# Three routings of a four-layer attention and mixture-of-experts kernel, written out and worked in two halves

## The chip, the cores and the metric

The kernel runs on one NeuronCore of one Trainium2 chip. Time is the device time of one execution in microseconds (us); the figure compared is the median over runs. The engines that matter here are TensorE (PE; its weight loads are listed apart as PEld), VectorE (DVE), ScalarE (ACT), GpSimd (POOL) and SyncE (SP), which issues most of the DMAs. Each engine works its own queue strictly in order, and engines wait for each other at semaphores.

## What is computed

Four layers act on x of 32 x 128 tokens with 128 features. Each adds a cross-attention with 16 heads and then a feed-forward stage with a choice of experts. The three stages whose choice is computed here are those of layers 0, 1 and 3 (layer 2 gets its experts as an input). Reduced to the choice:

```python
# layer 0: 8 experts, the best 2; layer 1: 8 experts, the best 1
router_logits = x_flat @ gate_w
router_probs = jax.nn.softmax(router_logits, axis=-1)
expert_idx = jnp.argmax(router_probs, axis=-1)          # layer 1
# layer 3: 64 experts, the best 8, their weights normalised
probs = jax.nn.softmax(logits.astype(jnp.float32), axis=-1)
w, idx = jax.lax.top_k(probs, TOP_K)
w = (w / jnp.sum(w, axis=-1, keepdims=True)).astype(x.dtype)
shared = shared * jax.nn.sigmoid(x @ shared_gate_w)     # one more column of scores
```

The input x of each is the LayerNorm of the residual stream.

## The kernel before

The 4096 tokens are 32 tiles of 128 (`NT`), in 8 groups of 4 (`NG`, `GT`). The residual stream `c.x` stays in SBUF for the whole program. A layer is a list of blocks: `project` and `attend` (attention), then `route` (L686) and the experts: `gated_mlp` in layer 0, `places` and `routed_gelu` in layer 1, `dispatch` and `experts` in layer 3, and `finish` at the very end. Every block ends with a barrier of all engines, so the next block begins only when the last instruction of `route` is done. The order on each engine is the order in which the code writes its instructions; nothing reorders them.

`route` is one function for layers 0, 1 and 3 (`rows` marks layer 1, `big` layer 3). It runs as follows.

- LayerNorm chain (`ln_vector`, `ln_scalar`): a few small DVE instructions and one square root on ScalarE give `c.rstd`, the inverse deviation.
- Per group of four tiles: DVE writes the normalised tiles to `xn` (L760), TensorE transposes them into a PSUM bank (L853), ScalarE copies the bank to `xnT` (L823), TensorE multiplies by the gate weights (L859), ScalarE copies the scores to `logits` (L826). `xn` and `xnT` have two buffers. TensorE works the transposes of a group ahead of the score matmuls of the group before it.
- GpSimd copies what later blocks need: in layers 0 and 3 the transposed rows from `xnT` to `c.xT` (L743), in layer 1 the rows from `xn` to `c.v` (L740). `c.xT` and `c.v` are the same memory. In layer 3 SP also stores the rows to a table in HBM (L727); DVE waits for the store of two groups ago before it writes `xn` again.
- The groups run in hardware loops (`Fori`), two groups a turn, with the first two groups and the last step outside on TensorE and ScalarE (`run_steps`).
- When all 32 tiles have scores, the softmax and the selection run over all tiles at once: maximum (L773), subtraction (L774), the exponential on ScalarE (L836), sum (L777), reciprocal, product (L779). In layers 0 and 1 each expert is then compared with each other one (L786, L788; 15 instructions), the results are summed to a rank (L791), and the gates follow (L792). In layer 3 `max` finds the best eight of each tile (L796, 32 instructions), `match_replace` marks them (L799, 32), and the weights of these are normalised (L801 to L807). Nearly every step waits for the one before it (`link`).
- `load_table` runs a one-element activation, so that the function table of ScalarE is loaded at a chosen place: Exp behind the last copy of scores, Gelu or Silu behind the exponential.

Of the kernel before, what the change touches and what calls it, by code (L numbers as in the profile page):

```python
# [73 lines left out]
def free(n):  # L74
    return n + 1
# [610 lines left out]
def route(nc, c, layer, experts, top, loads):  # L686
# [6 lines left out]
    (xn_ready, xt_psum, xt_ready, xt_kept, log_psum, log_ready, soft, exp_ready, gate_ready, gate_in) = semaphores(  # L693
        nc, c, pre, "xn xtp xt keep lp log soft exp shared gate")
    loaded, = semaphores(nc, c, pre, "loaded")
    table_out = semaphores(nc, c, pre, "out0 out1")
    E = loads[0][0].shape[-1]
    gate = loads[0][0]
    big, rows = layer == 3, layer == 1
    xt_bank, log_bank = [c.bank[n] for n in (0, 1)], [c.bank[n] for n in (2, 3)]  # L700
    with ExitStack() as own, nc.Block() as block:
        xn, xnT, logits, mx, tot = scratch(nc, own, pre, dict(
            xn=([P, 2, GT, P], F32), xnT=([P, 2, GN], F32), logits=([P, NT, E], F32), mx=([P, NT], F32),
            tot=([P, NT], F32)))
        if not big:
            above, rank = scratch(nc, own, pre, dict(
                above=([P, NT, experts, experts], F32), rank=([P, NT, experts], F32)))
        else:
            top8, rest = scratch(nc, own, pre, dict(top8=([P, NT, 8], F32), rest=([P, NT, experts], F32)))
        scores = logits[:, :, 0:experts]  # L710

        def Group(i, r, lag):
            return Item(i - lag, r, 2, NG)

        @block.sync
        def _(sp):
# [3 lines left out]
            if big:  # L720
                for s in table_out:
                    sp.sem_inc(s, 16)
                with sp.Fori(0, NG // 2) as it:
                    for b in range(2):
                        g = it * 2 + b
                        sp.wait_ge(xn_ready, done(g))
                        sp.dma_start(c.table[bass.ds(g * GN, GN), 0:P].rearrange("(j t) f -> t j f", t=P), xn[:, b]).then_inc(table_out[b], 16)  # L727
                for s in table_out:
                    sp.wait_ge(s, 16 * (NG // 2 + 1))
            sp.wait_ge(loaded, 16 * (len(loads) - 1))  # L730

        @block.gpsimd
        def _(pool):
            pool.sem_inc(xt_kept, 2)
            with pool.Fori(0, NG // 2) as it:
                for b in range(2):
                    g = it * 2 + b
                    if rows:
                        pool.wait_ge(xn_ready, done(g))
                        nc.gpsimd.tensor_copy(c.v[:, bass.ds(g * GT, GT), :], xn[:, b]).then_inc(xt_kept, 1)  # L740
                    else:
                        pool.wait_ge(xt_ready, done(g))
                        nc.gpsimd.tensor_copy(c.xT[:, bass.ds(g * GN, GN)], xnT[:, b, :]).then_inc(xt_kept, 1)  # L743
            pool.wait_ge(xt_kept, done(NG - 1))

        @block.vector
        def _(dve):
            dve.sem_inc(xn_ready, 2)
            ln_vector(nc, c, dve, ln)
            with dve.Fori(0, NG // 2) as it:  # L750
                for b in range(2):
                    g = it * 2 + b
                    dve.wait_ge(xt_psum, free(g))
                    if rows:
                        dve.wait_ge(xt_kept, free(g))
                    if big:
                        dve.wait_ge(table_out[b], it * 16 + 16)
                    for j in range(GT):
                        t = g * GT + j
                        last = nc.vector.tensor_scalar(xn[:, b, j, :], c.x[:, t, :], c.mv[:, t, 0:1],  # L760
                                                       c.rstd[:, bass.ds(t, 1)], ALU.subtract, ALU.mult)
                    last.then_inc(xn_ready, 1)
# [1185 lines left out]
```

## Time and profile before

| | before |
|---|---|
| median of 3 runs | 1535.23 us (1532.59 to 1538.24) |
| the profiled execution | 1530.68 us |
| its span, first to last instruction | 1528.7 us |
| mean granted TensorE clock | 0.846 of full speed |
| busy: PE, DVE, ACT, POOL | 1202.3, 911.8, 603.5, 531.7 us |
| routing of layer 0, first DMA to last DVE instruction | 229.0 to 262.3 us |
| routing of layer 1 | 566.2 to 600.1 us |
| routing of layer 3 | 1262.6 to 1318.8 us |

The times of the profile count from the start of the span. A row of the timeline gives start, duration, engine, line of the code, operation, output and inputs, and in brackets how long the engine was idle before it and what released it; instructions of one line that follow each other are merged into one row, whose duration runs from the first start to the last end. Names carry a prefix: `r_xn` is `xn` of `route`, `p_xn` that of `project`; `v_sb` is the memory of `c.v` and `c.xT`.

### The profile page before, as it was taken

To read this page: it belongs to the slowest core of one execution; us is meant where nothing else is said; L and a number is where in the kernel's file an instruction comes from. 1 tells how busy PE (TensorE), PEld (TensorE's weight loads), DVE (VectorE), ACT (ScalarE), POOL (GpSimd) and SP (SyncE) were. 2 spreads that over 40 slices of the span, in tenths; PEclk is the share of its full clock that TensorE was granted. 3 is DMA by queue.
4 is the path that set the end of the run, shared out by engine and by line. 5 is a ranking of instruction groups with operands and counts; after the bars stand their busy time and mean duration, and the time that the engine had idled before them with its cause. 6 is when DMAs were issued, how large, how long until landed. Compare 5 with 4: busy or idle time off the path is not lost. (4 is left out here: it accounts for less than half of the span.)

```text
span 1528.7 us, 37173 instructions
## 1 busy us (share of the span) xinstructions
PE 1202.3 (79%) x13655; PEld 809.2 (53%) x13655; DVE 911.8 (60%) x2234; ACT 603.5 (39%) x1508; POOL 531.7 (35%) x1037
## 2 busy tenths in 40 slices
PE   2999986998899975399189999966699995385630
PEld 1566655665566654399156656544356655254420
DVE  6577755555768865133564555548668865883325
ACT  1256652222356652266123444431146663052210
POOL 2145512000345510704432334201635521067850
PEclk9899995999899985599688999978889995595555
DMA  5000001900000011223100000010000002412329
GB/s 191 1 4 3 3 3 59 280 1 1 1 2 3 3 59 67 69 78 96 37 1 2 2 3 3 3 56 1 0 2 2 3 2 66 168 54 53 52 36 272
DMA packets 84170, 66.54 MB, mean 44 GB/s; under 512 B 10593, under 2 KB 80033, under 8 KB 82977
## 3 DMA queue, kind: packets, MB, share of 16 engines
q1 hardware_dynamic: 75808, 54.80, 11.7%
q0 software_dynamic: 8192, 9.45, 3.1%
q8 instruction: 111, 1.82, 0.5%
q14 instruction: 59, 0.48, 0.1%
HBM read 39.92 MB, written 24.30 MB: 42 GB/s over the span
## 5 line engine op out<-in xcount | busy, mean ns | idle before, releaser
L482 DVE TENSOR_REDUCE a_m<-psum 128x4 f32<-128x512 f32 x512 | 329.8, 686 | 218.5 <-PE psum L385 92.7
L524 ACT ACTIVATE a_pt<-psum 128x512 f32<-128x512 f32 x512 | 294.2, 601 | 267.2 <-PE psum L413 267.2
L369 PE MATMUL psum<-h_kbd,h_qT 32*128 32x512 f32 x1024 | 322.0, 679 | 23.9 <-PEq L183 21.6
L378 PE MATMUL psum<-h_qbd,h_kT 32*128 32x512 f32 x1024 | 306.7, 654 | 0.0
L569 POOL CAST max_parts<-a_m 128x16 bf16<-128x16 f32 x128 | 25.1, 196 | 365.4 <-DVE a_m L482 365.4
L422 PE MATMUL psum<-a_pt,v_x 128*32 128x128 f32 x4096 | 139.1, 277 | 1.0 <-ACT a_at L552 1.0
L369 PEld LDWEIGHTS psum<-h_kbd,h_qT 32*128 32x128 f32 x1024 | 91.9, 193 | 76.9 <-issue 47.7
L413 PEld LDWEIGHTS psum<-a_mt,minus_sb 32*128 32x128 bf16 x2048 | 86.5, 94 | 84.6 <-issue 69.8
L422 PEld LDWEIGHTS psum<-a_pt,v_x 128*32 128x32 f32 x4096 | 104.6, 110 | 14.8 <-issue 1.8
L413 PE MATMUL psum<-a_mt,minus_sb 32*128 32x128 bf16 x2048 | 109.2, 216 | 0.0
L378 PEld LDWEIGHTS psum<-h_qbd,h_kT 32*128 32x128 f32 x1024 | 86.4, 187 | 2.8 <-issue 1.6
L385 PE MATMUL psum<-mask_sb,ident_rows 32*128 32x512 bf16 x1024 | 82.8, 386 | 0.0
L311 PE MATMUL psum<-ident_sb,p_xn 128*128 128x128 f32 x128 | 21.6, 295 | 73.6 <-DVE p_xn L200 73.6
L1253 ACT ACTIVATE e_h<-psum,e_w 128x128 f32<-128x128 f32 x192 | 54.9, 368 | 29.6 <-PE psum L1224 29.0
L593 POOL TENSOR_SCALAR h_kbd<-h_kT,head_of 128x512 f32<-128x512 f32 x96 | 65.2, 692 | 0.0
L593 POOL TENSOR_SCALAR h_qbd<-h_qT,head_of 128x512 f32<-128x512 f32 x96 | 65.2, 692 | 0.0
L311 PEld LDWEIGHTS psum<-ident_sb,p_xn 128*128 128x128 f32 x128 | 16.4, 150 | 90.7 <-DVE p_xn L200 54.2
L385 PEld LDWEIGHTS psum<-mask_sb,ident_rows 32*128 32x128 bf16 x1024 | 35.7, 95 | 51.0 <-issue 37.8
L546 ACT ACTIVATE a_mt<-psum 128x128 bf16<-128x128 bf16 x128 | 34.7, 271 | 60.9 <-PE psum L446 60.9
L604 POOL TENSOR_TENSOR x_sb<-x_sb,b_rows 128x512 f32<-128x512 f32 x32 | 40.7, 1272 | 46.7 <-SPq L354 46.7
L1187 POOL DMA_INDIRECT v_sb<-slots_y,w_slot x32 | 31.3, 978 | 70.8 <-DMA slots_y<-e_y 61.7
L1676 DVE TENSOR_SCALAR x_ys<-psum,x_rows 64x128 f32<-64x128 f32 x64 | 22.4, 350 | 56.1 <-DMA sum_rows<-x_ys,w_sumidx 44.3
(255 smaller groups left out, 2511.4 us busy)
## 6 DMA issues: line engine op xcount, KB each, us to landing
sum_rows<-zero_row SPq DMA_DIRECT2D x1, 8320.0 KB, 36.4
end_sums<-sum_rows SPq DMA_DIRECT2D x16, 512.0 KB, 7.3
w_up<-in_f_up SPq DMA_DIRECT2D x1, 4096.0 KB, 17.5
slots_x<-zero_row SPq DMA_DIRECT2D x2, 1536.0 KB, 10.2
e_xb<-slots_x SPq DMA_DIRECT2D x48, 64.0 KB, 1.9
slots_y<-e_y SPq DMA_DIRECT2D x48, 64.0 KB
w_w<-in_f_w SPq DMA_DIRECT2D x1, 2064.0 KB, 7.4
x_sb<-in_x SPq DMA_DIRECT2D x4, 512.0 KB, 6.2
```

What stands on the lines that cost most here:

```text
L311: last = nc.tensor.transpose(xt_bank[g % 2][:, j * P:(j + 1) * P], xn[:, g % 2, j, :], c.ident[:])
L369: return nc.tensor.matmul(score_bank[job % 3], c.qT[r, tokens(t)], c.kbd[r, t // GT % 2, :, within(t)], start=True, stop=not masked)
L378: nc.tensor.matmul(turned_bank[job % 3], c.kT[r, tokens(t)], c.qbd[r, t // GT % 2, :, within(t)], start=True, stop=False)
L385: return nc.tensor.matmul(bank, c.ident_rows[r, s, :], c.mask[r, side, s].rearrange("p h k -> p (h k)"), start=False, stop=stop)
L413: last = nc.tensor.matmul(turned_bank[(4 * st + n) % 3][:, j * P:(j + 1) * P], c.minus[r, j, :], mt[r, st % 2, :], start=False, stop=j == 3)
L422: last = nc.tensor.matmul(pv[32 * g:32 * g + 32, f, :], c.vx[:, t % 2, h, :], pt[:, t % 2, h, :], start=odd == 0, stop=odd == 1)
L482: nc.vector.reduce_max(m[:, t % 2, 4 * r:4 * r + 4], score_bank[job % 3].rearrange("p (h k) -> p h k", h=4), AX).then_inc(maxed, 1)
L524: nc.scalar.activation(pt[:, t % 2, 4 * r:4 * r + 4, :].rearrange("p h q -> p (h q)"), turned_bank[job % 3], ACT.Exp, scale=scale).then_in ...
L546: nc.scalar.activation(mt[:, t % 2, :], mt_turned, ACT.Identity).then_inc(mt_ready, 1)
L593: last = nc.gpsimd.tensor_scalar(wide[:, g % 2, j, :], of[:, g * GN:(g + 1) * GN], c.head_of[:, j:j + 1], 1.0, ALU.mult, ALU.mult)
L604: nc.gpsimd.tensor_tensor(c.x[:, part, :], c.x[:, part, :], c.brow[:, 2 * layer + 1:2 * layer + 2, :].to_broadcast([P, GT, P]), ALU.add).t ...
L1253: last = nc.scalar.activation(h[:, b % HB, k * P:(k + 1) * P], h_bank[b % 2][:, k * P:(k + 1) * P], ACT.Gelu, bias=w1[:, b % WB, FF + k:FF ...
```

## The change

Only `route` changes. It does the following.

- The hardware loops are gone; all eight groups are written out on every engine.
- The copies on GpSimd are gone. ScalarE writes the transposed rows straight to `c.xT` in layers 0 and 3, DVE the rows straight to `c.v` in layer 1, and TensorE reads them there.
- `xn` has four buffers (`RING`) instead of two, and the table's stores in layer 3 have four semaphores. In layer 1 there is no `xn` any more.
- In layer 3 ScalarE normalises: DVE computes one small `offset` = −mean x rstd, and ScalarE then runs four Identity activations a group, with `rstd` as scale and `offset` as bias per partition.
- Softmax and selection run in two halves of 16 tiles. The first half needs the scores of groups 0 to 3. Its exponential stands on ScalarE behind the copy of the scores of group 5, the sixth (`EXP_LAG`), that of the second half behind the last copy.
- The table of Exp is loaded behind the square root of the LayerNorm chain, ahead of the first copy. The sigmoid of the shared gate stands behind the second exponential.

```diff
+    RING, HALF, EXP_LAG = 4, NG // 2, 2
...
+        def normal(g):
+            return c.v[:, g * GT:(g + 1) * GT, :] if rows else xn[:, g % RING]
+
+        def turned(g):
+            return xnT[:, g % 2, :] if rows else c.xT[:, g * GN:(g + 1) * GN]
...
+                for g in range(NG):
+                    sp.wait_ge(xn_ready, g + 1)
+                    sp.dma_start(c.table[g * GN:(g + 1) * GN, 0:P].rearrange("(j t) f -> t j f", t=P), normal(g)
+                                 ).then_inc(table_out[g % RING], 16)
...
-        @block.gpsimd
-        def _(pool):
...
             ln_vector(nc, c, dve, ln)
-            with dve.Fori(0, NG // 2) as it:
...
+            if big:
+                nc.vector.scalar_tensor_tensor(offset[:], c.mv[:, :, 0], -1.0, c.rstd[:], ALU.mult, ALU.mult
+                                               ).then_inc(offset_ready, 1)
+            else:
+                for g in range(NG):
+                    if not rows and g >= RING:
+                        dve.wait_ge(xt_psum, g - RING + 1)
                     for j in range(GT):
                         t = g * GT + j
-                        last = nc.vector.tensor_scalar(xn[:, b, j, :], c.x[:, t, :], c.mv[:, t, 0:1],
-                                                       c.rstd[:, bass.ds(t, 1)], ALU.subtract, ALU.mult)
+                        last = nc.vector.tensor_scalar(normal(g)[:, j, :], c.x[:, t, :], c.mv[:, t, 0:1],
+                                                       c.rstd[:, t:t + 1], ALU.subtract, ALU.mult)
                     last.then_inc(xn_ready, 1)
-            dve.wait_ge(log_ready, done(NG - 1))
...
+            for half in range(2):
+                H = NT // 2
+                tiles = slice(half * H, (half + 1) * H)
+                scores, m, total = logits[:, tiles, 0:experts], mx[:, tiles], tot[:, tiles]
+                wide = [P, H, experts]
+                dve.wait_ge(log_ready, (half + 1) * HALF)
+                link(nc.vector.reduce_max(m, scores, AX))
+                nc.vector.tensor_tensor(scores, scores, m.rearrange("p (t a) -> p t a", a=1).to_broadcast(wide),
+                                        ALU.subtract).then_inc(shifted, 1)
+                dve.wait_ge(exp_ready, half + 1)
...
             ln_scalar(nc, c, act, ln)
+            load_table(nc, c, ACT.Exp)
+
+            def normalize(g):
+                if g == 0:
+                    act.wait_ge(offset_ready, 1)
+                if g >= RING:
+                    act.wait_ge(xt_psum, g - RING + 1)
+                    act.wait_ge(table_out[g % RING], 16 * (g // RING))
+                for j in range(GT):
+                    t = g * GT + j
+                    last = nc.scalar.activation(normal(g)[:, j, :], c.x[:, t, :], ACT.Identity,
+                                                bias=offset[:, t:t + 1], scale=c.rstd[:, t:t + 1])
+                last.then_inc(xn_ready, 1)
+
+            def exponentials(half):
+                part = logits[:, half * NT // 2:(half + 1) * NT // 2, 0:experts]
+                act.wait_ge(shifted, half + 1)
+                nc.scalar.activation(part, part, ACT.Exp).then_inc(exp_ready, 1)
+
+            if big:
+                normalize(0)
+            for i in range(NG + 1):
+                if big and i + 1 < NG:
+                    normalize(i + 1)
+                if i < NG:
+                    act.wait_ge(xt_psum, i + 1)
+                    if rows and i >= 2:
+                        act.wait_ge(log_psum, i - 1)
+                    nc.scalar.activation(turned(i), xt_bank[i % 2], ACT.Identity).then_inc(xt_ready, 1)
+                g = i - 1
+                if g >= 0:
+                    act.wait_ge(log_psum, g + 1)
+                    nc.scalar.activation(logits[:, g * GT:(g + 1) * GT, :],
...
+                if g == HALF - 1 + EXP_LAG:
+                    exponentials(0)
+            exponentials(1)
             if big:
-                act.wait_ge(log_ready, done(NG - 1))
-                nc.scalar.activation(c.shared_gate[:], logits[:, :, experts], ACT.Sigmoid).then_inc(gate_ready, 1)
-            load_table(nc, c, ACT.Exp)
-            act.wait_ge(soft, 2)
-            nc.scalar.activation(scores, scores, ACT.Exp).then_inc(exp_ready, 1)
+                nc.scalar.activation(c.shared_gate[:], logits[:, :, experts], ACT.Sigmoid)
             load_table(nc, c, ACT.Gelu if layer == 1 else ACT.Silu)
```

How the order moves. ScalarE at the end of the routing of layer 0, before (up to the `L135` rows the second half of the loop's body; then come the last copy of scores, the table of Exp and the one exponential, and the table of Silu):

```order
L819 REGISTER_ALU
L823 ACTIVATE r0_xnT<-psum 128x512
L826 ISA
L826 ACTIVATE r0_logits<-psum 128x32
L135 REGISTER_ALU
L135 COMPARE_AND_BRANCH
L826 ACTIVATE r0_logits<-psum 128x32
L115 ACT_TABLE_LOAD
L115 ACTIVATE table_out<-zero_row 128x1
L836 ACTIVATE r0_logits<-r0_logits 128x256
L115 ACT_TABLE_LOAD
L115 ACTIVATE table_out<-zero_row 128x1
```

and after (`L834` is the copy of transposed rows, `L838` that of scores, `L823` an exponential of half the tiles):

```order
L838 ACTIVATE r0_logits<-psum 128x32
L834 ACTIVATE v_sb<-psum 128x512
L838 ACTIVATE r0_logits<-psum 128x32
L823 ACTIVATE r0_logits<-r0_logits 128x128
L834 ACTIVATE v_sb<-psum 128x512
L838 ACTIVATE r0_logits<-psum 128x32 x2
L823 ACTIVATE r0_logits<-r0_logits 128x128
L115 ACT_TABLE_LOAD
L115 ACTIVATE table_out<-zero_row 128x1
```

The first exponential stands between the copies of scores of groups 5 and 6 now, and no table is loaded ahead of the second one; the table of Exp is loaded ahead of the first copy (the diff's `load_table(nc, c, ACT.Exp)`).

ScalarE in the groups of layer 3, before (the end of the loop's body, then what follows it):

```order
L823 ACTIVATE r3_xnT<-psum 128x512
L826 ISA
L826 ACTIVATE r3_logits<-psum 128x260
L135 REGISTER_ALU
L135 COMPARE_AND_BRANCH
L826 ACTIVATE r3_logits<-psum 128x260
L833 ACT_TABLE_LOAD
L833 ACTIVATE shared_gate<-r3_logits 128x32
L115 ACT_TABLE_LOAD
L115 ACTIVATE table_out<-zero_row 128x1
L836 ACTIVATE r3_logits<-r3_logits 128x32x64
```

and after (`L816` is a normalisation, two groups with the exponential behind the second, then the last copies and the second exponential):

```order
L816 ACTIVATE r3_xn<-x_sb,r3_offset,ln_rstd 128x128 x4
L834 ACTIVATE v_sb<-psum 128x512
L838 ACTIVATE r3_logits<-psum 128x260
L816 ACTIVATE r3_xn<-x_sb,r3_offset,ln_rstd 128x128 x4
L834 ACTIVATE v_sb<-psum 128x512
L838 ACTIVATE r3_logits<-psum 128x260
L823 ACTIVATE r3_logits<-r3_logits 128x16x64
L834 ACTIVATE v_sb<-psum 128x512
L838 ACTIVATE r3_logits<-psum 128x260 x2
L823 ACTIVATE r3_logits<-r3_logits 128x16x64
```

Four normalisations stand ahead of each copy of transposed rows now; DVE had them before.

DVE in layer 3 before (the last normalisation of the loop's body, then the chain over all tiles):

```order
L760 TENSOR_SCALAR r3_xn<-x_sb,mean_var,ln_rstd 128x128
L750 REGISTER_ALU
L750 COMPARE_AND_BRANCH
L773 TENSOR_REDUCE r3_mx<-r3_logits 128x32
L774 TENSOR_TENSOR r3_logits<-r3_logits,r3_mx 128x32x64
L777 TENSOR_REDUCE r3_tot<-r3_logits 128x32
L778 RECIPROCAL r3_tot<-r3_tot 128x32
L779 TENSOR_TENSOR r3_logits<-r3_logits,r3_tot 128x32x64
L796 MAX r3_top8<-r3_logits 128x8 x32
```

and after (the `offset`, then the first half up to its selection; the second half repeats these rows behind it):

```order
L91 TENSOR_TENSOR ln_rstd<-ln_newt,ln_rstd0 128x32
L739 SCALAR_TENSOR_TENSOR r3_offset<-mean_var,ln_rstd 128x32
L764 TENSOR_REDUCE r3_mx<-r3_logits 128x16
L765 TENSOR_TENSOR r3_logits<-r3_logits,r3_mx 128x16x64
L768 TENSOR_REDUCE r3_tot<-r3_logits 128x16
L769 RECIPROCAL r3_tot<-r3_tot 128x16
L770 TENSOR_TENSOR r3_logits<-r3_logits,r3_tot 128x16x64
L789 MAX r3_top8<-r3_logits 128x8 x16
L792 MATCH_REPLACE r3_rest<-r3_top8,r3_logits 128x64 x16
L794 TENSOR_REDUCE r3_tot<-r3_top8 128x16
```

DVE has no normalisation any more, and its chain starts with 16 tiles.

## Rows read from the trace of the kernel before

**Rows 1.** Table of stretches: PE, PEld, DVE, ACT, POOL busy, clock, DMA share, GB/s.
```profile
231.30:253.00 21.70, 20.14 (x96) 19.67 (x96) 10.96 (x32) 6.35 (x16) 5.06 (x8) 0.50 0.13 43
253.00:262.50 9.50, 0.00 (x0) 0.00 (x0) 8.06 (x22) 3.29 (x6) 0.00 (x0) 0.50 0.00 1
...
1288.80:1319.00 30.20, 0.00 (x0) 0.00 (x0) 27.64 (x107) 6.37 (x7) 0.00 (x0) 0.50 0.00 0
```

**Rows 2.** Timeline of layer 0: inverse deviation, normalisation, transposes, score matmuls.
```profile
230.65 0.19 DVE L91 TENSOR_TENSOR ln_rstd<-ln_newt,ln_rstd 128x32 f32<-128x32 f32 x1
...
231.34 2.33 DVE L760 TENSOR_SCALAR r_xn<-x_sb,mean_var,ln_rstd 128x128 f32 x8 [0.50 <-DVE ln_rstd L91]
232.57 0.71 PEld L853 LDWEIGHTS psum<-ident_sb,r_xn 128*128 128x128 f32 x4 [5.62 <-issue]
...
234.42 1.83 PEld L859 LDWEIGHTS psum<-w_gate,r_xnT 128*128 128x128 f32 x8
```

**Rows 3.** Timeline of layer 0: sixth and last copy of scores, then the chain.
```profile
248.76 0.20 ACT L826 ACTIVATE r_logits<-psum 128x32 f32 x1 [0.89 <-PE psum L859]
...
252.81 0.20 ACT L826 ACTIVATE r_logits<-psum 128x32 f32<-128x32 f32 x1 [1.40 <-PE psum L859]
...
253.04 0.42 DVE L773 TENSOR_REDUCE r_mx<-r_logits 128x32 f32<-128x256 f32 x1 [6.64 <-ACT r_logits L826]
...
254.43 0.40 ACT L836 ACTIVATE r_logits<-r_logits 128x256 f32<-128x256 f32 x1
...
256.24 0.42 DVE L788 TENSOR_TENSOR r_above<-r_logits 128x256 f32<-128x256 f32 x1
256.58 0.21 DVE L786 TENSOR_TENSOR r_above<-r_logits 128x32 f32<-128x32 f32 x1
...
261.89 0.42 DVE L792 SCALAR_TENSOR_TENSOR gates<-r_rank,r_logits 128x256 f32<-128x256 f32 x1
```

**Rows 4.** Timeline of the first `project` block, where the same normalisation is written out.
```profile
25.44 0.19 DVE L91 TENSOR_TENSOR ln_rstd<-ln_newt,ln_rstd 128x32 f32<-128x32 f32 x1
25.67 2.14 DVE L200 TENSOR_SCALAR p_xn<-x_sb,mean_var,ln_rstd 128x128 f32<-128x128 f32 x8
```

**Rows 5.** Timeline of layer 1: inverse deviation, first score matmul, sixth copy, end.
```profile
567.87 0.19 DVE L91 TENSOR_TENSOR ln_rstd<-ln_newt,ln_rstd 128x32 f32<-128x32 f32 x1
...
572.17 1.83 PEld L859 LDWEIGHTS psum<-w_gate,r_xnT 128*128 128x128 f32 x8
...
586.51 0.20 ACT L826 ACTIVATE r_logits<-psum 128x32 f32 x1 [0.94 <-PE psum L859]
...
599.64 0.42 DVE L792 SCALAR_TENSOR_TENSOR gates<-r_rank,r_logits 128x256 f32<-128x256 f32 x1
```

**Rows 6.** Timeline of layer 3: inverse deviation, first score matmul, a store's wait, sixth copy.
```profile
1264.28 0.19 DVE L91 TENSOR_TENSOR ln_rstd<-ln_newt,ln_rstd 128x32 f32<-128x32 f32 x1
...
1268.20 1.83 PEld L859 LDWEIGHTS psum<-w_gate,r_xnT 128*128 128x128 f32 x8
...
1274.97 2.44 DVE L760 TENSOR_SCALAR r_xn<-x_sb,mean_var,ln_rstd 128x128 f32 x8 [3.52 <-DMA table<-r_xn]
...
1284.29 0.39 ACT L826 ACTIVATE r_logits<-psum 128x260 f32 x1 [0.98 <-PE psum L859]
```

**Rows 7.** Timeline of layer 3: the chain's maximum, its exponential, its last step.
```profile
1288.76 2.29 DVE L773 TENSOR_REDUCE r_mx<-r_logits 128x32 f32<-128x2048 f32 x1 [6.92 <-ACT r_logits L826]
...
1293.40 1.91 ACT L836 ACTIVATE r_logits<-r_logits 128x2048 f32<-128x2048 f32 x1 [1.59 <-DVE r_logits L774]
...
1316.54 2.29 DVE L807 TENSOR_TENSOR gates<-r_logits,r_tot 128x2048 f32<-128x2048 f32 x1
```

**Rows 8.** Groups by line (busy, mean ns, idle before), and four scalings in the timeline.
```profile
L823 ACT ACTIVATE r_xnT<-psum 128x512 f32<-128x512 f32 x24 | 14.3, 597 | 27.7 <-PE psum L853 27.7
L648 ACT ACTIVATE s_yg<-psum,shared_gate 128x128 f32<-128x128 f32 x32 | 9.2, 383 | 1.9 <-POOL x_sb L628 1.9
...
1341.04 1.15 ACT L648 ACTIVATE s_yg<-psum,shared_gate 128x128 f32<-128x128 f32 x4
```

More of the change, by code:

```diff
@@ L692, in route @@
     ln = semaphores(nc, c, pre, "var root chain")
[L693 to L696, printed above, removed]
+    (xn_ready, xt_psum, xt_ready, log_psum, log_ready, soft, shifted, exp_ready, offset_ready, gate_in, loaded) = semaphores(
+        nc, c, pre, "xn xtp xt lp log soft shift exp offset gate loaded")
+    big, rows = layer == 3, layer == 1
+    RING, HALF, EXP_LAG = 4, NG // 2, 2
+    table_out = semaphores(nc, c, pre, " ".join(f"out{n}" for n in range(RING)))
     E = loads[0][0].shape[-1]
     gate = loads[0][0]
-    big, rows = layer == 3, layer == 1
     xt_bank, log_bank = [c.bank[n] for n in (0, 1)], [c.bank[n] for n in (2, 3)]
     with ExitStack() as own, nc.Block() as block:
[L702 to L705, printed above, removed]
+        logits, mx, tot = scratch(nc, own, pre, dict(
+            logits=([P, NT, E], F32), mx=([P, NT], F32), tot=([P, NT], F32)))
+        if rows:
+            xnT, = scratch(nc, own, pre, dict(xnT=([P, 2, GN], F32)))
+        else:
+            xn, = scratch(nc, own, pre, dict(xn=([P, RING, GT, P], F32)))
+        if big:
+            top8, rest, offset = scratch(nc, own, pre, dict(
+                top8=([P, NT, 8], F32), rest=([P, NT, experts], F32), offset=([P, NT], F32)))
+        else:
             above, rank = scratch(nc, own, pre, dict(
                 above=([P, NT, experts, experts], F32), rank=([P, NT, experts], F32)))
[L708 to L713, printed above, removed]
+        def normal(g):
+            return c.v[:, g * GT:(g + 1) * GT, :] if rows else xn[:, g % RING]
+        def turned(g):
+            return xnT[:, g % 2, :] if rows else c.xT[:, g * GN:(g + 1) * GN]
         @block.sync
@@ L728, in _ @@
-                for s in table_out:
-                    sp.wait_ge(s, 16 * (NG // 2 + 1))
-            sp.wait_ge(loaded, 16 * (len(loads) - 1))
-        @block.gpsimd
-        def _(pool):
[L734 to L744, printed above, removed]
+                    sp.wait_ge(s, 16 * (NG // RING))
@@ L858, in step @@
                     for j in range(GT):
[L859 removed]
+                        last = nc.tensor.matmul(log_bank[g % 2][:, j * E:(j + 1) * E], turned(g)[:, j * P:(j + 1) * P],
                                                 gate, start=True, stop=True)
                     last.then_inc(log_psum, 1)
[L863 removed]
 def gated_mlp(nc, c, w):
```

123 lines of the change are left out of this document (45 added, 78 removed).

## The prediction

> **What bounds the kernel now.** I read the table of stretches first, for the three routings alone, then the timeline of each routing from its first normalisation to its last DVE instruction. The chain of waits is no help: it covers only the last 40 us, behind the routings. A routing has two parts that follow each other. In the first, eight groups of four tiles go through TensorE; in layer 0 TensorE is busy for 20.14 of 21.70 us there, at a granted clock of 0.50, which is the lower level of 1.2 GHz [rows 1]. So TensorE is the bound of that part, at about 2.5 us a group, and a shorter DVE or GpSimd step saves nothing inside it. In the second part TensorE does nothing (0.00 us) and DVE works off one chain: 9.5 us in layer 0 and 30.2 us in layer 3 [rows 1]; in layer 1 it is as long as in layer 0, for from the sixth copy of scores to the end it is 262.31−248.96 = 600.06−586.71 = 13.35 us in both [rows 3, 5]. That is the part which can be put beside the first one. Before each, the first normalisation waits for the last step of the LayerNorm chain.
>
> The sums below are made against the profiled execution (span 1528.7 us, its own time 1530.68 us). It is 4.55 us under the median of 1535.23, so I subtract the gain from the median.
>
> **Start of the routings in layers 0 and 1.** In layer 0 the inverse deviation is ready at 230.65+0.19 = 230.84, the first DVE normalisation starts at 231.34, the first transpose at 232.57, the first score matmul at 234.42 [rows 2]. The same DVE instruction written out without a loop starts 0.04 us after the inverse deviation (25.44+0.19 = 25.63 to 25.67) and eight of them take 2.14 us, so four about 1.1 [rows 4]. After the change the first transpose therefore comes at 230.84+0.04+1.1+0.05 = 232.03: 0.55 us earlier. From the first transpose to the first score matmul it is 1.85 us (transposes, then the ScalarE copy), and that stays. In layer 1 the first score matmul comes 572.17−568.06 = 4.1 us after the inverse deviation [rows 5], because two buffers and the GpSimd copies hold DVE up; written out it is 0.04+1.1+0.05+1.85 = 3.05, so 1.05 us earlier.
>
> **No GpSimd copies, rings of four.** The copies ran beside a TensorE that was busy all the time, so inside the eight groups their removal is worth nothing in layers 0 and 1: from the first score matmul to the sixth copy of scores it is 248.76−234.42 = 14.34 us in layer 0 and 586.51−572.17 = 14.34 in layer 1 [rows 2, 3, 5], and TensorE's stream of transposes and matmuls is the same afterwards. In layer 3 the same stretch is 1284.29−1268.20 = 16.09 us, since DVE waits for stores of the table (3.52 us in the row at 1274.97) [rows 6]. A ring of four gives each store two more groups, 5 us, which covers the longest wait; 1.7 us go.
>
> **ScalarE normalises in layer 3.** Its queue per group: four normalisations, one copy of 0.60 us, one of 0.39 us [rows 6, 8]. The trace has no ScalarE instruction with both a bias and a scale read per partition from SBUF. The nearest row scales 128x128 by one such operand: four overlap into 1.15 us, and without overlap they would be 4 x 0.383 = 1.53 us [rows 8]. So a group costs ScalarE 1.15+0.5+0.35 = 2.0 us (copies overlapping a little) to 1.53+0.60+0.39 = 2.52 us, beside TensorE's 2.5. I take 2.2: TensorE stays the bound. At the upper end the five groups up to the first exponential lose 5 x 0.1 = 0.5 us. Even at nothing for the normalisations the stretch can't drop below TensorE's 14.4. The Trainium skill ("ScalarE: Activation LUTs", What ACT_TABLE_LOAD costs) gives about 93 ns more for each per-partition operand; an estimate from that page is four in 1.6 us, and the layer's gain would be half a microsecond smaller by it. Start: the inverse deviation is there at 1264.47 [rows 6]; then comes one small DVE instruction (0.25 with its hand-over) and two groups of normalisations ahead of the first copy (2.3 to 3.1 us), the copy 0.6: first score matmul at 1267.7 to 1268.4, I take 1268.0, 0.2 us earlier than now.
>
> **The halves, layers 0 and 1.** Halving an operation leaves its fixed part: 256 elements take 0.42 us [rows 3] and 2048 take 2.29 [rows 7], so 1.04 ns an element and 0.15 fixed, about 0.2 with the hand-over between chained steps; a half costs half plus 0.1. For the fifteen comparisons that don't wait for each other the distance of 0.34 us for 256 elements [rows 3] leaves 0.04 each. The chain behind the exponential runs now from 254.94 (0.11 behind the end of the exponential at 254.83) to 262.31: 7.37 us. A half is 7.37/2 + 15 x 0.04 + 5 x 0.1 = 4.8 us. Ahead of it stand maximum and subtraction, now 0.9 us, a half 0.65, and the exponential, now 0.40, a half 0.35 with hand-over. The table load, now between scores and exponential, lies behind the square root, under the 3 us until the first copy. The first half's exponential stands in ScalarE's queue behind the sixth copy of scores; DVE had 5 us for its maximum and subtraction by then. So, with the sixth copy ending at 248.96: 0.35 + 4.8 (first half) + 0.65+0.35+4.8 (second half) = 10.95 us later, 259.9, against 262.31 now. The last copy ends 4.05 us after the sixth [rows 3], sooner than the first half's 5.15, so DVE never waits for it. Gain 2.4, with the start **2.95 us in layer 0**. In layer 1: sixth copy 586.71 plus 10.95 = 597.65, against 599.64+0.42 = 600.06: 2.4, with the start **3.45 us**.
>
> **The halves, layer 3.** Behind the exponential DVE works now from 1295.41 (1293.40+1.91+0.10) to 1316.54+2.29 = 1318.83: 23.4 us [rows 7]. A half is 11.7 + 9 x 0.1 = 12.6. Maximum and subtraction are 4.64 now, a half 2.5; the exponential a half 1.1. The sixth copy of scores starts at 1268.0+14.4 = 1282.4 and ends at 1282.8. Then 1.1 + 12.6 + 2.5 + 1.1 + 12.6 = 29.9: the end is at 1312.7, a gain of **6.1 us**. Of that 1.9 is the earlier matmul part, 4.2 the hidden half less its fixed parts.
>
> **Sum** 2.95 + 3.45 + 6.1 = 12.5 us; what follows each routing starts from a barrier and shifts with it. 1535.23 − 12.5 = **1522.7 us**. Bounds: the fixed parts of a half may be 0.5 us more or less in layers 0 and 1 and 1 us in layer 3, the normalisations cost 0 to 0.5; that gives 9.5 to 14.5, or 1520.7 to 1525.7. The three runs lie 3 us either way, and about 0.5% (7.7 us) is what a measurement of this kernel can tell from no change.
>
> **Rivals.** (a) *ScalarE becomes the bound in layer 3.* Place: its queue, where the copy that TensorE waits for stands behind four normalisations. It decides as soon as a group takes ScalarE over 2.5 us, and the unoverlapped sum of 2.52 lies on that line. If besides each copy still had to wait for its transposes as now (27.7 us in 24 copies, 1.15 each [rows 8]), a group would take 3.7 us, the sixth copy come 5 x 1.2 = 6 us later and the gain be 6.5: 1528.7. The four overlapped in 1.15 us speak against it. The Trainium skill ("ScalarE: Activation LUTs", Rules for kernel authors) sends plain multiplies and adds to VectorE as up to about three times faster in bf16; in fp32 rows 8 and 4 show about the same price on both engines. Chance 0.09.
> (b) *The clock rises.* If TensorE were granted 2.4 GHz in the written-out routings, five groups would take 6 us less in layers 0 and 1, about 2 us less in layer 3, where ScalarE's 2.0 us bound: 12.5+14 = 26.5, 1508.7 us. Against: with TensorE busy 20.14 of 21.70 us the row shows 0.50 throughout, and its stream is the same after. The Trainium skill ("TensorE: Matmul & The Clock Gate", Why this matters for your kernels) says that keeping TensorE continuously busy releases the clock; the trace of these stretches disagrees with it. Chance 0.04.
> (c) *The first half isn't hidden* (slower). Place: DVE's queue, where the first half stands behind 32 normalisations, and ScalarE's, where its exponential stands behind copies. If it began only after the last copy, layers 0 and 1 would end two halves of 5.8 = 11.6 us after it, against 9.3 now: +2.3 each less the starts of 0.55 and 1.05; layer 3 two of 16.2 against 30.1: +2.3 less 1.9. Sum +3.4: 1538.6. It decides as soon as the exponential comes after the last copy; by the order in the queues it has two groups of slack. Chance 0.05.
> (d) Nothing that I can price reaches 7.7 us slower; 0.02 for it.
>
> **Numbers.** Forecast 0.80. Faster by over 0.5%: 0.76 of it, (b) 0.04, a third of (a) 0.03, together 0.83; within 0.5%: 0.04 of it, 0.06 of (a), (c): 0.15; slower 0.02. The range takes the bounds, the spread of runs and (a): 1516.5 to 1530.
>
> **What would show it.** Right: each routing's first half of DVE work under TensorE's last groups; TensorE's stretch of 14.3 us unchanged at clock 0.50, 14.4 in layer 3; DVE's tail behind the last copy near 7 us in layers 0 and 1 and 26 in layer 3, without gaps but for one exponential; no load of a table there. Wrong: a ScalarE group over 2.5 us in layer 3, a gap on TensorE between groups, a first-half exponential later than the sixth copy, or a later stage that takes back what was won.

## The result and the profile after

The changed kernel takes 1520.03 us (median of 6 runs, 1516.29 to 1525.52), the kernel before beside it 1533.91 us (6 runs, 1531.19 to 1538.24). The ratio is 0.9908, 95% interval 0.9879 to 0.9938: 13.9 us or 0.9% faster, where 12.5 us and 1522.7 us were forecast. The profiled execution has a span of 1514.5 us at a mean granted clock of 0.855.

Measured from the end of the inverse deviation (the last step of the LayerNorm chain, L91) to the end of the last DVE instruction, the three routings take, in us:

| kernel (profiled execution) | layer 0 | layer 1 | layer 3 | sum | span less sum |
|---|---|---|---|---|---|
| before | 31.48 | 32.00 | 54.36 | 117.84 | 1410.9 |
| after | 28.03 | 28.03 | 47.97 | 104.03 | 1410.5 |
| gain, measured | 3.45 | 3.97 | 6.39 | 13.81 | 0.4 |
| gain, forecast | 2.95 | 3.45 | 6.1 | 12.5 | 0 |

In this pair of profiles the whole gain lies in the routings, and each has a little more than forecast. That the rest differs by only 0.4 us is chance: over all profiles of this document it scatters by 15 us (see the repeat below). The table of stretches of the kernel after (columns as in [rows 1]) first, layer 0 in two pieces, layer 1, and layer 3 in four:

```profile
230.90:252.50 21.60, 20.07 (x96) 19.64 (x96) 12.78 (x53) 6.75 (x18) 0.00 (x0) 0.50 0.17 55
252.50:259.10 6.60, 0.00 (x0) 0.00 (x0) 5.78 (x24) 1.80 (x3) 0.00 (x0) 0.50 0.00 0
561.80:583.50 21.70, 20.07 (x96) 19.64 (x96) 12.76 (x54) 6.78 (x19) 0.00 (x0) 0.50 0.51 211
1257.80:1267.20 9.40, 7.02 (x34) 6.65 (x34) 0.19 (x1) 9.00 (x24) 0.00 (x0) 0.50 0.41 131
1267.20:1277.40 10.20, 7.27 (x57) 6.34 (x56) 2.86 (x3) 10.20 (x27) 0.00 (x0) 1.00 0.39 121
1277.40:1279.90 2.50, 1.97 (x8) 1.78 (x8) 2.40 (x4) 0.69 (x3) 0.00 (x0) 0.50 0.00 0
1279.90:1305.90 26.00, 0.00 (x0) 0.00 (x0) 24.16 (x113) 4.08 (x5) 0.00 (x0) 0.50 0.00 0
```

Against [rows 1], TensorE's busy time in layer 0 is the same (20.07 us, before 20.14) at the same clock of 0.50, and the stretch in which it does nothing has shrunk from 9.5 to 6.6 us, in layer 3 from 30.2 to 26.0. New, and given a chance of only 0.04 in the prediction: in the middle of layer 3 the granted clock is 1.00, the level of 2.4 GHz, for some 10 us, and there ScalarE is busy all the time (10.20 of 10.20) and TensorE no longer.

The timeline of layer 0 after, which answers [rows 2, 3]: inverse deviation, normalisation, first score matmul, the first half's maximum; then the sixth copy of scores with the first exponential behind it, the first half's chain, the last copy, and the second half:

```profile
230.68 0.19 DVE L91 TENSOR_TENSOR ln_rstd<-ln_newt,ln_rstd 128x32 f32<-128x32 f32 x1
230.90 0.20 ACT L115 ACTIVATE table_out<-zero_row 128x1 f32<-128x1 f32 x1
230.91 7.27 DVE L747 TENSOR_SCALAR r_xn<-x_sb,mean_var,ln_rstd 128x128 f32<-128x128 f32 x28
...
233.94 1.78 PEld L865 LDWEIGHTS psum<-w_gate,v_sb 128*128 128x128 f32 x8
...
243.44 0.29 DVE L764 TENSOR_REDUCE r_mx<-r_logits 128x16 f32<-128x128 f32 x1 [3.07 <-ACT r_logits L838]
...
248.12 0.20 ACT L838 ACTIVATE r_logits<-psum 128x32 f32<-128x32 f32 x1 [0.91 <-PE psum L865]
248.21 0.30 ACT L823 ACTIVATE r_logits<-r_logits 128x128 f32<-128x128 f32 x1
248.55 0.28 DVE L768 TENSOR_REDUCE r_tot<-r_logits 128x16 f32<-128x128 f32 x1 [4.49 <-ACT r_logits L823]
...
252.28 0.20 ACT L838 ACTIVATE r_logits<-psum 128x32 f32<-128x32 f32 x1 [1.51 <-PE psum L865]
252.98 0.29 DVE L783 SCALAR_TENSOR_TENSOR gates<-r_rank,r_logits 128x128 f32<-128x128 f32 x1
253.19 0.28 DVE L764 TENSOR_REDUCE r_mx<-r_logits 128x16 f32<-128x128 f32 x1
...
253.83 0.31 ACT L823 ACTIVATE r_logits<-r_logits 128x128 f32<-128x128 f32 x1 [1.35 <-DVE r_logits L765]
254.17 0.29 DVE L768 TENSOR_REDUCE r_tot<-r_logits 128x16 f32<-128x128 f32 x1 [0.38 <-ACT r_logits L823]
...
258.61 0.29 DVE L783 SCALAR_TENSOR_TENSOR gates<-r_rank,r_logits 128x128 f32<-128x128 f32 x1
```

The first half's chain (248.55 to 253.27, 4.72 us) lies beside TensorE's last two groups; DVE goes from it into the second half without a gap. The row to notice is the one at 248.55: DVE had been idle for 4.49 us, since its subtraction, because the exponential stands behind the sixth copy in ScalarE's queue. ScalarE's table is loaded by 230.90, ahead of everything, and no load stands between scores and exponential any more. Layer 1 reads the same to 0.01 us.

Layer 3 after, which answers [rows 6, 7]: the ScalarE normalisations, the first score matmul, one group at the high clock, the sixth copy with the first exponential, the start of the second half, the end:

```profile
1257.57 0.19 DVE L91 TENSOR_TENSOR ln_rstd<-ln_newt,ln_rstd 128x32 f32<-128x32 f32 x1
1257.80 0.19 DVE L739 SCALAR_TENSOR_TENSOR r_offset<-mean_var,ln_rstd 128x32 f32<-128x32 f32 x1
1258.03 3.18 ACT L816 ACTIVATE r_xn<-x_sb,r_offset,ln_rstd 128x128 f32<-128x128 f32 x8
...
1261.96 1.83 PEld L865 LDWEIGHTS psum<-w_gate,v_sb 128*128 128x128 f32 x8
...
1271.05 0.38 ACT L838 ACTIVATE r_logits<-psum 128x260 f32<-128x260 f32 x1
1271.32 1.65 ACT L816 ACTIVATE r_xn<-x_sb,r_offset,ln_rstd 128x128 f32<-128x128 f32 x4
1272.86 0.59 ACT L834 ACTIVATE v_sb<-psum 128x512 f32<-128x512 f32 x1
1273.02 0.42 PEld L857 LDWEIGHTS psum<-ident_sb,r_xn 128*128 128x128 f32 x4 [0.84 <-ACT r_xn L816]
...
1273.33 0.38 ACT L838 ACTIVATE r_logits<-psum 128x260 f32<-128x260 f32 x1
...
1275.62 0.39 ACT L838 ACTIVATE r_logits<-psum 128x260 f32<-128x260 f32 x1
1275.88 1.07 ACT L823 ACTIVATE r_logits<-r_logits 128x1024 f32<-128x1024 f32 x1
1276.99 1.22 DVE L768 TENSOR_REDUCE r_tot<-r_logits 128x16 f32<-128x1024 f32 x1 [3.05 <-ACT r_logits L823]
...
1289.53 1.21 DVE L764 TENSOR_REDUCE r_mx<-r_logits 128x16 f32<-128x1024 f32 x1
...
1304.51 1.23 DVE L800 TENSOR_TENSOR gates<-r_logits,r_tot 128x1024 f32<-128x1024 f32 x1
```

Copies of scores come every 2.28 us there (1271.05, 1273.33, 1275.62). TensorE waits 0.84 us a group there for the normalised rows (the row at 1273.02): ScalarE is the bound of this stretch. Before the rise the pitch is TensorE's: the eight weight loads of a group start at 1261.96, 1264.42 and 1266.87, 2.45 us apart.

### The profile page after: what moved, and what is told of

Read it like the earlier page. It is cut to its first block and busy times, and to the rows that moved or that the text cites. A ratio compares the mean times of both kernels' runs of the same rounds, so it can differ in the third digit from the quotient of the medians.

```text
span 1514.5 us, 36670 instructions
## 1 busy us (share of the span) xinstructions
PE 1197.8 (79%) x13655; PEld 804.5 (53%) x13655; DVE 904.7 (60%) x2258; ACT 614.9 (41%) x1543; POOL 516.2 (34%) x1013
## 5 line engine op out<-in xcount | busy, mean ns | idle before, releaser
L369 PE MATMUL psum<-h_kbd,h_qT 32*128 32x512 f32 x1024 | 320.9, 676 | 24.1 <-PEq L183 21.6
L311 PEld LDWEIGHTS psum<-ident_sb,p_xn 128*128 128x128 f32 x128 | 16.5, 151 | 89.8 <-DVE p_xn L200 51.9
```

The costliest lines, as they stand in the source:

```text
L311: last = nc.tensor.transpose(xt_bank[g % 2][:, j * P:(j + 1) * P], xn[:, g % 2, j, :], c.ident[:])
L369: return nc.tensor.matmul(score_bank[job % 3], c.qT[r, tokens(t)], c.kbd[r, t // GT % 2, :, within(t)], start=True, stop=not masked)
```

## The experiments

The times below are those of each profile, since a change of 1 to 5 us in the routings is hard to see in a whole of 1520; the ratio to the kernel before stands where several runs were timed.

**Written out alone.** The kernel after without halves, with GpSimd's copies, rings (the buffers of `xn` and `xnT`) of two and DVE normalising in layer 3: that is the kernel before without its hardware loops, and with the table of Exp loaded early.

```diff
-    RING, HALF, EXP_LAG = 4, NG // 2, 2
+    RING, HALF, EXP_LAG = 2, NG // 2, 2
...
+                    nc.gpsimd.tensor_copy(c.v[:, g * GT:(g + 1) * GT, :], xn[:, g % RING]).then_inc(kept, 1)
...
+                    nc.gpsimd.tensor_copy(c.xT[:, g * GN:(g + 1) * GN], xnT[:, g % 2, :]).then_inc(kept, 1)
...
-            for half in range(2):
-                H = NT // 2
+            for half in range(1):
+                H = NT
...
-                normalize(0)
...
-                    normalize(i + 1)
```

> The routings as in the kernel before, with two buffers, GpSimd copies, DVE normalising everywhere and one pass over 32 tiles, but written out without loops and with the table of Exp loaded early. A routing is measured from the end of the inverse deviation to the end of its last DVE instruction: before 31.5, 32.0 and 54.4 us in layers 0, 1 and 3, changed kernel 28.0, 28.0 and 48.0. Theory 'halves' (the gain is softmax and selection beside TensorE): only 0.5 us at each start and 0.5 us for the table in layers 0 and 1 go: about 30.5, 31.0 and 53.9, 2.5 us in all. Rival 'loops' (the gain is the register and branch instructions and the waits at the turns of the loop): most of the 13.8 us is here, routings near 28.5, 28.5 and 49.

Measured: 30.38, 30.58 and 52.25 us; ratio to before 0.9969 (0.9948 to 0.9989). So the two together give 1.10, 1.42 and 2.11 us, a third of the gain. In layer 0 half of it is the start (first score matmul 3.07 us behind the inverse deviation, before 3.58), and the rest mostly the table load, which has gone from between scores and exponential. Layer 1 has 0.88 us from the start (3.23, before 4.11) and the rest in the same way, so about 1 us of the whole belongs to the table load and not to the loops. Layer 3 was the surprise. Its rows of this kernel, normalisation on DVE:

```profile
1273.81 2.43 DVE L755 TENSOR_SCALAR r_xn<-x_sb,mean_var,ln_rstd 128x128 f32<-128x128 f32 x8 [1.46 <-DMA table<-r_xn]
...
1277.69 2.60 DVE L755 TENSOR_SCALAR r_xn<-x_sb,mean_var,ln_rstd 128x128 f32<-128x128 f32 x8 [1.45 <-DMA table<-r_xn]
```

With a ring of two still, the wait for the table's stores has fallen from 3.52 us [rows 6] to 1.46, and the sixth copy of scores ends 18.05 us behind the inverse deviation, before 20.21. What the loops held up was cured by writing them out, and not by the ring: from the first score matmul to the sixth copy the stretch is 1.50 us shorter, the start 0.66.

**No halves.** The kernel after, one pass over 32 tiles.

```diff
-            for half in range(2):
-                H = NT // 2
+            for half in range(1):
+                H = NT
...
-                if g == HALF - 1 + EXP_LAG:
-                    exponentials(0)
-            exponentials(1)
+            exponentials(0)
```

> The changed kernel with softmax and selection over all 32 tiles at once behind the last copy of scores; rings, ScalarE normalising in layer 3 and no copies stay. Theory 'halves': layers 0 and 1 take 21.6 us to the last copy and then a chain of 8.8 (9.3 less the table load), 30.4 each; layer 3 takes 22 us and then 30.1, 52.1. In all 8.9 us slower than the changed kernel, 5 us faster than before. Rival 'copies and rings': less than 2 us slower than the changed kernel.

Measured: 30.38, 30.37 and 52.75 us, 9.47 us more than after, of it 2.35, 2.34 and 4.78; ratio to before 0.9965 (0.9942 to 0.9988). The halves are two thirds of the gain. The end of layer 0, whose inverse deviation is ready at 235.03:

```profile
264.99 0.42 DVE L783 SCALAR_TENSOR_TENSOR gates<-r_rank,r_logits 128x256 f32<-128x256 f32 x1
```

Set beside the kernel above, this one has lost the copies, has rings of four and normalises on ScalarE, and the three routings together are 0.29 us longer (0.00, -0.21, +0.50): these three edits are worth nothing without the halves.

**GpSimd's copies and rings of two back.** The kernel after with `RING = 2` and the copies of before, halves kept.

```diff
-    RING, HALF, EXP_LAG = 4, NG // 2, 2
+    RING, HALF, EXP_LAG = 2, NG // 2, 2
...
+                    nc.gpsimd.tensor_copy(c.v[:, g * GT:(g + 1) * GT, :], xn[:, g % RING]).then_inc(kept, 1)
...
+                    nc.gpsimd.tensor_copy(c.xT[:, g * GN:(g + 1) * GN], xnT[:, g % 2, :]).then_inc(kept, 1)
```

> The changed kernel with the copies back on GpSimd and two buffers for rows and transposed rows instead of four or none; halves and ScalarE normalising stay. Theory 'halves': layer 0 unchanged at 28.0 to 28.3 us, layer 1 about 1 us longer (DVE held up at the start), layer 3 1 to 2 us longer (stores of the table): 2 to 3 us in all. Rival 'copies and rings': 8 us or more in all.

Measured: 28.44, 28.22 and 48.36 us, 1.0 us more than after, less than was expected. Where it comes from in layer 0 is in three rows of this kernel's timeline, the first half's comparisons:

```profile
253.58 0.63 POOL L740 COPY v_sb<-r_xnT 128x512 f32<-128x512 f32 x1 [1.84 <-ACT r_xnT L846]
253.65 0.69 DVE L789 TENSOR_TENSOR r_above<-r_logits 128x112 f32<-128x112 f32 x1
...
258.11 0.31 ACT L833 ACTIVATE r_logits<-r_logits 128x128 f32<-128x128 f32 x1 [1.77 <-DVE r_logits L775]
```

A comparison of 112 elements takes 0.27 us in the kernel after; beside the last GpSimd copy it takes 0.69. That makes the first half 0.42 us longer, and the second half's exponential 0.41 later. The Trainium skill ("GPSIMD Engine Reference", 1. Specifications) says that GpSimd shares its SBUF interfaces with VectorE, with contention for instructions with two SBUF inputs; the row agrees. The other two layers lose their time elsewhere. In layer 1 a normalisation beside a GpSimd copy takes 0.63 us instead of 0.34 three times, and the first score matmul comes 3.23 us behind the inverse deviation instead of 3.07; its first half is not slowed. In layer 3 the sixth copy ends at 18.65 us instead of 18.24, and the end moves by as much: copies came 2.28 us apart, the distance at the high clock, for two groups ahead of it and not for four. What the rings and the copies cost apart from each other was not tried.

**VectorE normalises in layer 3 again.** Everything else as after.

```diff
-            if big:
-                nc.vector.scalar_tensor_tensor(offset[:], c.mv[:, :, 0], -1.0, c.rstd[:], ALU.mult, ALU.mult
-                                               ).then_inc(offset_ready, 1)
-            else:
-                for g in range(NG):
+            for g in range(NG):
...
+                    if big:
+                        dve.wait_ge(table_out[g % RING], 16 * (g // RING))
...
-                normalize(0)
...
-                    normalize(i + 1)
```

> The changed kernel with DVE normalising in layer 3 too (four buffers, halves, no copies). My prediction took ScalarE's normalising to be worth nothing beside a TensorE that is the bound: layer 3 then is 47.6 us against 48.0 (first score matmul 3.05 us behind the inverse deviation instead of 4.2, then 2.45 us a group at the lower clock, since TensorE is dense again as in layers 0 and 1). Rival 'ScalarE frees DVE': DVE's 8.8 us of normalisations delay its first half, and layer 3 takes 50 us or more. Clock: 0.50 in the matmul part if the rise to 2.4 GHz seen in the changed kernel's layer 3 goes with ScalarE's pace; a rise here too if it does not.

Measured: 28.02, 28.01 and 44.37 us. Layer 3 is 3.6 us shorter than after, which neither theory had. Its stretches before and around the sixth copy (inverse deviation at 1272.28), then rows of its timeline (first score matmul, three copies of scores, the first exponential):

```profile
1272.20:1282.80 10.60, 9.22 (x44) 8.88 (x45) 8.46 (x33) 3.86 (x9) 0.00 (x0) 0.50 0.69 210
1282.80:1290.00 7.20, 6.00 (x54) 5.72 (x52) 4.47 (x5) 5.14 (x10) 0.00 (x0) 1.00 0.11 36
```

```profile
1275.35 1.78 PEld L847 LDWEIGHTS psum<-w_gate,v_sb 128*128 128x128 f32 x8
...
1283.89 0.39 ACT L820 ACTIVATE r_logits<-psum 128x260 f32<-128x260 f32 x1 [0.24 <-PE psum L847]
...
1285.17 0.39 ACT L820 ACTIVATE r_logits<-psum 128x260 f32<-128x260 f32 x1 [0.24 <-PE psum L847]
...
1286.45 0.39 ACT L820 ACTIVATE r_logits<-psum 128x260 f32<-128x260 f32 x1 [0.24 <-PE psum L847]
1286.82 1.06 ACT L809 ACTIVATE r_logits<-r_logits 128x1024 f32<-128x1024 f32 x1
```

Here the clock rises too, 10.5 us behind the inverse deviation, and now a group takes 1.28 us (1283.89, 1285.17, 1286.45), TensorE's own speed, where with ScalarE it took 2.28. At the low clock both kernels have the same 2.45. So ScalarE's normalising costs the 1.1 us of the later start (first score matmul 4.20 us behind the inverse deviation, here 3.07) and, once the clock is up, a pitch bound by ScalarE. Most of the 3.6 us hangs on the clock: at 2.45 us a group throughout, the sixth copy would have ended 17.7 us behind the inverse deviation and not 14.56. The one run of 1527.85 us says nothing on the whole, for the span less the routings is 1425.6 in it.

**The first exponential one group earlier.** The kernel after with one number altered.

```diff
-    RING, HALF, EXP_LAG = 4, NG // 2, 2
+    RING, HALF, EXP_LAG = 4, NG // 2, 1
```

> The changed kernel with one number altered: the first half's exponential stands behind the fifth copy of scores and not the sixth. Theory (the first half starts as soon as its exponential is through; VectorE has its maximum and subtraction ready 1 us before the fifth copy in layers 0 and 1): first exponential ends near 15.6 instead of 17.6 us behind the inverse deviation, the first half at 20.4, before the last copy at 21.6; the end is then bound by the last copy, 27.5 us against 28.0, a gain of 0.5 and not of 2.1. In layer 3 the first exponential comes one group (2.3 us) earlier only if VectorE has the maximum and subtraction of 2.5 us done by then; the fourth copy is the earliest start for these, 2 x 2.3 us ahead of the sixth, so 2.1 us earlier and 45.9 against 47.97. Rival (ScalarE, which waits for VectorE's subtraction now, holds up the copies behind it): the last copy of scores moves 0.5 us or more later, and layers 0 and 1 gain nothing.

Measured: 27.35, 27.35 and 46.03 us, gains of 0.68, 0.68 and 1.94 on after. Layer 0 of this kernel:

```profile
254.38 0.29 DVE L783 SCALAR_TENSOR_TENSOR gates<-r_rank,r_logits 128x128 f32<-128x128 f32 x1
...
256.13 0.20 ACT L838 ACTIVATE r_logits<-psum 128x32 f32<-128x32 f32 x1 [1.51 <-PE psum L865]
256.36 0.29 DVE L764 TENSOR_REDUCE r_mx<-r_logits 128x16 f32<-128x128 f32 x1 [1.69 <-ACT r_logits L838]
```

The last copy ends at the same 21.60 us behind the inverse deviation as in after, so the earlier exponential held up nothing, and the first half is done 1.69 us before the last scores: these two layers are now bound by TensorE's last group. In layer 3 of this run the clock fell back after 3 us, and the last copy came at 23.70 us instead of 22.12; the end was still 1.94 us earlier, since DVE's chain decides it. About 1 us of that delay isn't the clock: the exponential (1.06 us) stands ahead of the next group's normalisations, and the sixth copy ends 3.44 us behind the fifth, where a group at the low clock takes 2.45. So the rival named a real effect, which costs nothing in the end.

**The kernel after once more, and the best of the pieces.** Both were timed beside the same runs of the kernel before (median 1535.52 us of 11).

> The changed kernel once more, unaltered, beside the kernel before, to set the routings' own saving against the whole. Theory (everything comes from the three routings, 117.84 - 104.03 = 13.8 us, and the code between them only scatters with TensorE's clock): again 13.8 us or 0.9% under the kernel before, ratio near 0.991; routings of 28.0, 28.0 and 47 to 49 us in the profile, the third by when the clock rises in it. Rival (part of the saving was a lucky clock outside the routings, since the one-change kernels showed 1526 to 1534 us): ratio 0.994 to 0.998 with the same routings.

Measured: 1519.03 us (6 runs), ratio 0.9898 (0.9858 to 0.9939; 16.5 us by the medians); routings of 28.02, 28.03 and 48.12 us, 13.7 us less than before. The rival's ratio of 0.994 to 0.998 lies outside the interval, if barely. The span less the routings is 1415.1 us, 4.6 more than in the first profile, and 4.2 of that lies in the first attention, between its inverse deviation and that of the routing. The two stretches, first of the kernel after, then of this repeat:

```profile
25.45:230.87 205.42, 195.77 (x3392) 128.50 (x3392) 138.71 (x316) 106.37 (x246) 77.42 (x200) 0.96 0.01 3
```

```profile
25.45:235.50 210.05, 200.06 (x3392) 130.92 (x3392) 138.78 (x319) 106.39 (x246) 77.45 (x200) 0.94 0.01 3
```

The same 3392 matmuls take 4.3 us more of TensorE at a mean clock of 0.94 against 0.96. Over the nine profiles the span less the routings goes from 1410.5 to 1425.6 us in code that no edit touches, more than the whole gain, which is why the routings are compared and not the spans.

The best of the pieces (`lead` is the maximum and subtraction of a half) has DVE normalising in layer 3, the earlier exponential, and in layer 3 the second half's maximum and subtraction inside the first half's chain:

```diff
-    RING, HALF, EXP_LAG = 4, NG // 2, 2
+    RING, HALF, EXP_LAG = 4, NG // 2, 1
...
-                normalize(0)
...
-                    normalize(i + 1)
...
                         last = nc.vector.max(top8[:, t, :], logits[:, t, 0:experts])
                     link(last)
+                    if half == 0:
+                        lead(1)
```

> Three edits to the changed kernel: VectorE normalises in layer 3 too; the first half's exponential stands one group earlier in ScalarE's queue, behind the fifth copy of scores; in layer 3 the maximum and subtraction of the second half stand inside the first half's chain, so that its exponential (1.1 us) is hidden. Theory (VectorE's chain behind the first exponential decides the end): layers 0 and 1 become bound by the last copy of scores at 21.6 us, 21.6 + 0.1 + 0.65 + 0.4 + 4.75 = 27.5 us each (28.0 in the changed kernel); layer 3 43.3 us if the clock rises in it as in the kernel with VectorE normalising (first exponential at 15.6, then 12.6 + 2.5 + 12.6), 43.8 if it does not. Sum 98.3 against 104.0, so 5.7 us under the changed kernel and 19.5 under the kernel before, ratio near 0.987. Rival (the earlier exponential holds up ScalarE's copies, so that TensorE and the last copy come later): layers 0 and 1 stay at 28 us or more, sum 99.5 or above.

Measured: 1511.98 us (6 runs, 1510.99 to 1518.59), ratio to before 0.9856 (0.9821 to 0.9891); routings of 27.35, 27.35 and 43.99 us, sum 98.69, where 98.3 was expected. It is 7.1 us under the repeat of the kernel after by the medians, of which the routings account for 5.5; the intervals of the two ratios overlap, so the order of the two kernels rests on the routings more than on the medians. Its rows in layer 3:

```profile
1278.44 1.06 ACT L817 ACTIVATE r_logits<-r_logits 128x1024 f32<-128x1024 f32 x1 [0.89 <-DVE r_logits L761]
...
1287.00 1.06 ACT L817 ACTIVATE r_logits<-r_logits 128x1024 f32<-128x1024 f32 x1 [4.54 <-DVE r_logits L761]
...
1293.31 1.23 DVE L806 TENSOR_TENSOR gates<-r_logits,r_tot 128x1024 f32<-128x1024 f32 x1
1294.45 1.21 DVE L772 TENSOR_REDUCE r_tot<-r_logits 128x16 f32<-128x1024 f32 x1
```

The second exponential, at 1287.00, lies under the first chain, and DVE's second chain follows without the 1.12 us of waiting that it has in after. The clock rose only 13.0 us behind the inverse deviation here, 2.5 us later than in the kernel with DVE normalising alone, though the code up to there is the same; the first exponential came 0.8 us later for it. Here too the earlier exponential holds up a copy, and TensorE waits 1.42 us for it, which DVE's chain covers.

## Why the prediction was right, point by point

**The bound.** Right in layers 0 and 1: TensorE is busy 20.07 of 21.6 us at 0.50, and only the start and DVE's tail became shorter. In layer 3 it holds only up to 1267.20; then there is a gap on TensorE in each group, one of the prediction's own signs of being wrong.

**The starts.** Layer 0: 0.51 us earlier (forecast 0.55); layer 1: 4.11 to 3.07, 1.04 (1.05). But in layer 1 the reason was wrong: it was given as the two buffers and the GpSimd copies, and with both of them the written-out kernel starts at 3.23, so 0.88 of it was the loop. Layer 3 failed: the first score matmul came 4.20 us behind the inverse deviation, at a place 0.67 us later than the 3.53 of the forecast (1268.0). The term at fault is the price of the normalisations. Four take 1.64 us and eight 3.18, above both ends that I took from the scaling with one operand (1.15 and 1.53). The estimate of 1.6 from the Trainium skill ("ScalarE: Activation LUTs", What ACT_TABLE_LOAD costs) is what the rows show. I had two rows and a page, and weighted the wrong one.

**ScalarE's group.** Forecast 2.0 to 2.52 with 2.2 taken; where ScalarE binds, 2.28. That TensorE stays the bound held at the low clock and fell at the high one. Rival (a) named the right place, but gave a threshold of 2.5 us, which is TensorE's group at 1.2 GHz; at 2.4 GHz it is 1.28, and ScalarE loses.

**The clock.** Rival (b) had a chance of 0.04 for all three layers. It came in layer 3 alone, for about 10 us. The later start (0.67 us, against) and the clock (for) cancelled: at 2.45 us a group throughout, the sixth copy would have ended 18.90 us behind the inverse deviation; it ended at 18.24, by the forecast 18.33. The matmul part of layer 3 therefore gained 1.96 us (forecast 1.9), right by two errors of opposite sign, which is luck. The argument against the rise, that TensorE's stream stays the same, did not hold in layer 3, and what decides the clock stays open.

**Rings and copies.** The 1.7 us of the table's stores did go, but the step was put at the wrong edit: rings of two, written out, gain 1.50 us of it. For the copies, the prediction's nothing in layers 0 and 1 was nearly right: they cost 0.2 us at the start of layer 1, and with the halves 0.4 us in layer 0, where the last copy lies beside the first half.

**The halves.** Mis-sized slightly, to the safe side. In layers 0 and 1 the routing ends 10.58 us behind the sixth copy, forecast 10.95: a chain of 4.72 and 4.73 us (4.8), maximum and subtraction 0.60 (0.65), and the first exponential overlaps the copy ahead of it. The part behind the sixth copy thus gained 2.77 us and not 2.4. In layer 3 the forecast stands nearly to the digit: a half 12.6 us (12.6), maximum and subtraction 2.46 (2.5), exponential 1.1 (1.1); the part behind the sixth copy gained 4.43 us (4.2).

**Rival (c)** didn't occur: the first exponential follows the sixth copy, two groups before the last one. But the step that places it was only half followed up. I counted DVE's 5 us until then as slack; it was idle time on the chain that sets the end, and the experiment with one group less shortened the three routings by 3.3 us together.

**What follows each routing** shifted with it, within a scatter of the untouched code of 15 us from profile to profile, as large as the whole gain; medians of six runs lessen it. That the measured 1520.03 us lies 2.7 us from the forecast is in part luck therefore. The range, 6.2 us below the forecast and 7.3 above, is narrower than this scatter. Its lower bound of the gain does not add up: 12.5 less 0.5, 0.5, 1 and 0.5 is 10.0, not 9.5; nothing rests on it.

## What to carry to other kernels

Where one engine's chain follows another's stream, work the chain in pieces beside the stream, and then look at the idle time ahead of the first piece: it is on the critical path now, and where the piece's first step stands in a third engine's queue decides it. Before a step is moved to another engine, ask what that engine's group costs against the bound at both of TensorE's clock levels, for it may become the bound just when TensorE gets faster. Written-out loops can cure a wait that looks like a lack of buffers, so try them apart.

## What the runs showed of the hardware

The clock: in layers 0 and 1 the granted clock is 0.50, the level of 1.2 GHz, throughout, in all nine profiles; TensorE is busy 20.07 of 21.60 us there in the kernel after. In layer 3, while TensorE works, it stays at 0.50 in the kernel before and in the written-out kernel, and rises to 1.00 in the seven other profiles, first 9 to 13 us behind the inverse deviation. The written-out kernel's matmuls of layer 3, first the whole stretch, then its first 10.5 us:

```profile
1270.17:1292.40 22.23, 20.43 (x96) 19.71 (x96) 9.91 (x32) 8.10 (x18) 5.15 (x8) 0.50 0.36 112
1270.17:1280.69 10.52, 9.16 (x43) 8.64 (x44) 7.09 (x24) 3.60 (x9) 2.57 (x4) 0.50 0.51 159
```

TensorE's busy time does not tell the cases apart. With DVE normalising in the kernel after it was busy 9.22 of 10.60 us, then the clock rose; here it is busy 9.16 of 10.52 us, and the clock stays low. And in the first attention it is busy 195.77 of 205.42 us at a mean clock of 0.96. The Trainium skill ("TensorE: Matmul & The Clock Gate", Why this matters for your kernels) says that keeping TensorE busy continuously gets it to the high clock; the first attention agrees with that, the routings of layers 0 and 1 do not. What decides it was not found.

A ScalarE activation with bias and scale both read per partition takes 0.48 us for 128 columns, as the median of 32 shows (the group in the kernel after; least, median and most in ns). With one such operand, and its input in PSUM, it is 0.383 [rows 8]. A DVE comparison beside a GpSimd copy takes 0.69 us instead of 0.27, as shown above.

```profile
L816 ACT ACTIVATE r_xn<-x_sb,r_offset,ln_rstd x32: 477/482/503, 1258.0 to 1274.8; 128x128 f32<-128x128 f32 x32
```
